# First product copied into the second bank, two bank sums on VectorE instead of five, weight sums on VectorE instead of GpSimd

**Trace summary.** One profiled execution on the slowest core, in us unless ns is written; L12 is line 12 of the kernel. 1 busy time (PEld: TensorE's weight loads), 2 busy tenths in 40 slices (PEclk: granted clock), 3 DMA queues, 4 the chain that ended last, 5 costly groups with the idle time before them and its releaser, 6 DMA issues. The chain is left out here.

```text
span 585.9 us, 8848 instructions
## 1 busy us (share of the span) xinstructions
PE 539.7 (92%) x3280; PEld 470.6 (80%) x3280; DVE 469.9 (80%) x581; ACT 313.9 (54%) x474; POOL 302.9 (52%) x295
## 2 busy tenths in 40 slices
PE   5998998998999998999999999998999888999983
PEld 4886676775788997899889888997898778889972
DVE  4695797678677789988888989768879988888765
ACT  4686766654645544454466545444665454454532
POOL 5589575456250455545484255544843554594413
PEclk8899999899999999999999999999999989999998
DMA  7323201300302311232222202233222022222501
GB/s 257 122 73 109 89 37 36 109 1 0 126 19 84 115 64 65 107 109 109 109 109 108 95 19 104 107 109 109 110 109 79 30 91 107 109 109 109 198 0 72
DMA packets 13722, 53.01 MB, mean 90 GB/s; under 512 B 2160, under 2 KB 2160, under 8 KB 10608
## 3 DMA queue, kind: packets, MB, share of 16 engines
q1 hardware_dynamic: 13680, 52.46, 24.9%
HBM read 50.35 MB, written 2.10 MB: 90 GB/s over the span
## 5 line engine op out<-in xcount | busy, mean ns | idle before, releaser
L469 POOL TENSOR_TENSOR pair_raw<-raw 128x512 f32<-128x512 f32 x24 | 41.3, 1722 | 185.8 <-DMA raw<-in_units 185.8
L536 PE MATMUL bank<-t_hi,pair_hi 128*128 128x256 f32 x276 | 80.1, 290 | 17.5 <-issue 9.9
L1417 DVE TENSOR_TENSOR pair_lo<-pair_raw,pair_hi 128x1024 fp32r<-128x1024 f32 x48 | 80.9, 1685 | 3.0 <-ACT pair_hi L1073 2.3
L1073 ACT ACTIVATE pair_hi<-pair_raw 128x1024 fp32r<-128x1024 f32 x48 | 50.9, 1062 | 57.8 <-POOL pair_raw L471 39.1
L536 PE MATMUL bank<-act_hi,pair_hi 128*128 128x512 f32 (+1 forms) x216 | 78.2, 362 | 0.7 <-ACT dt_row L907 0.5
L536 PE MATMUL bank<-down_hi,g_hl 128*128 128x512 f32 x196 | 77.5, 396 | 0.6 <-DVE g_hl L1464 0.5
L537 PE MATMUL bank<-down_lo,g_hl 128*128 128x512 f32 x196 | 77.3, 394 | 0.0
L538 PE MATMUL bank<-down_hi,g_hl 128*128 128x512 f32 x196 | 77.2, 394 | 0.0
L538 PE MATMUL bank<-t_hi,pair_lo 128*128 128x256 f32 x276 | 77.2, 280 | 0.0
L537 PE MATMUL bank<-t_lo,pair_hi 128*128 128x256 f32 x276 | 77.0, 279 | 0.0
L537 PE MATMUL bank<-act_lo,pair_hi 128*128 128x512 f32 (+1 forms) x216 | 75.1, 348 | 0.0
(11 more groups left out here) (177 smaller groups left out, 1429.4 us busy)
## 6 DMA issues: line engine op xcount, KB each, us to landing
raw<-in_units SPq DMA_DIRECT2D x24, 1024.0 KB, 4.8
down_raw<-in_downs SPq DMA_DIRECT2D x22, 512.0 KB, 5.7
pair_raw<-in_pairs SPq DMA_DIRECT2D x16, 512.0 KB, 3.3
resid<-in_x SPq DMA_DIRECT2D x8, 256.0 KB, 6.0
down_raw<-in_firsts_w SPq DMA_DIRECT2D x8, 256.0 KB, 3.6
out<-resid SPq DMA_DIRECT2D x8, 256.0 KB, 4.6
ln_b<-in_ln SPq DMA_DIRECT2D x2, 256.0 KB, 5.1
down_raw<-in_downs SPq DMA_DIRECT2D x1, 256.0 KB, 5.1
```

Source lines behind the costliest of these rows:

```text
L469: pool.tensor_tensor(total(S1), block(raw, A21), block(raw, A22), ALU.add).then_inc(sums, 1)
L536: pe.matmul(dst, w_hi, m_hi, start=start, stop=False, skip_group_check=shared)
L1073: act.activation(pair_hi[:, part, :, :, :].rearrange("p j k f -> p (j k f)"), pair_raw[:, part, :, :, :].rearrange("p j k f -> p (j k f)") ...
L1417: dve.tensor_tensor(pair_lo[:, part, :, :, :].rearrange("p j k f -> p (j k f)"), pair_raw[:, part, :, :, :].rearrange("p j k f -> p (j k f)"),
```

**Starting point.**

- median of 3 runs: 589.62 us (588.08 to 591.49)
- the profiled execution: 587.64 us, its span 585.9 us
- granted TensorE clock: 0.982 of full speed
- TensorE busy: 539.7 us (92%)
- VectorE busy: 469.9 us (80%)
- ScalarE busy: 313.9 us (54%)
- GpSimd busy: 302.9 us (52%)

**Reference program.**

```python
up = xt @ W_up.T
gate = silu(xt @ W_gate.T)
y = gate * up @ W_down.T
x = layernorm(x + y)
```

**Change tried.** The first product is copied by ScalarE from its bank into the second bank (B_2) instead of into SBUF, and the sixth product accumulates on top of it there, so that B_2 goes through u2, u3 and c21 by accumulation alone. ScalarE copies u2 and the fifth product out; VectorE keeps two sums (c22, c12) and gates in two halves, the first of them straight from B_2. The order of the products is 1, 5, 6, 2, 7, down projection, 3, 4. The four weight sums of a unit move from GpSimd's queue to VectorE's. The split A22 block gets a second buffer, used by odd units, in the SBUF of the two tiles left out. The same `weight_sums` is removed from GpSimd, and the waits on `p3_ps` that stood for the end of a unit become waits on `p4_ps`.

```diff
-        p1s = sb("p1s", [P, 2 * QT])
+        a22_hi = sb("a22_hi", [P, 2, 2, P], F32R)
         u2s = sb("u2s", [P, 2 * QT])
-        u3s = sb("u3s", [P, 2 * QT])
+        a22_lo = sb("a22_lo", [P, 2, 2, P], F32R)
...
+        def raw_split(u, part):
+
+            if part == 0:
+                return raw_hi[:, A11:A22, :, :, :], raw_lo[:, A11:A22, :, :, :]
+            if u % 2:
+                return [t.rearrange("p (s f) k q -> p s f k q", s=1) for t in (a22_hi[:, :, :, :], a22_lo[:, :, :, :])]
+            return raw_hi[:, A22:A21, :, :, :], raw_lo[:, A22:A21, :, :, :]
...
-            def raw_hl(i, f, k):
-                return raw_hi[:, i, f, k, :], raw_lo[:, i, f, k, :]
+            def raw_hl(u):
+                def of(i, f, k):
+                    hi, lo = raw_split(u, i // 2)
+                    return hi[:, i % 2, f, k, :], lo[:, i % 2, f, k, :]
+                return of
...
+                product(u, B_1, raw_hl(u), A11, act_hi[:, half, :, :], act_lo[:, half, :, :], 0, 0, True).then_inc(p1_ps, 1)
+
+            def product5(u, half):
                 pe.wait_ge(sum_lo_s[0], u - PLAIN + 1)
-                if u == PLAIN:
-                    pe.wait_ge(gated_rdy, STEPS)
-                wait(pe, c21_rdy, u - PLAIN)
-                pe.wait_ge(t_lo_s, 2 * (STAGE_OF[u] + 1))
-                product(u, B_2, sum_hl, S2, t_hi[half], t_lo[half], 2, 1, True).then_inc(p6_ps, 1)
-
-            def product5(u, half):
                 wait(pe, c12_rdy, u - PLAIN)
                 if u == PLAIN:
                     pe.wait_ge(h2t_lo, NCH)
+                pe.wait_ge(t_lo_s, 2 * (STAGE_OF[u] + 1))
                 product(u, B_3, sum_hl, S1, t_hi[half], t_lo[half], 0, 0, True).then_inc(p5_ps, 1)
+
+            def product6(u, half):
+
+                pe.wait_ge(p1_rdy, u - PLAIN + 1)
+                product(u, B_2, sum_hl, S2, t_hi[half], t_lo[half], 2, 1, False).then_inc(p6_ps, 1)
+
+            def product2(u, half):
+                product(u, B_1, raw_hl(u), A12, act_hi[:, half, :, :], act_lo[:, half, :, :], 2, 0, False).then_inc(p2_ps, 1)
 
             def product7(u, half):
                 pe.wait_ge(sum_lo_s[1], u - PLAIN + 1)
                 pe.wait_ge(u2_rdy, u - PLAIN + 1)
                 product(u, B_2, sum_hl, S3, t_hi[half], t_lo[half], 0, 1, False).then_inc(p7_ps, 1)
 
-            def product2(u, half):
-                pe.wait_ge(p1_rdy, u - PLAIN + 1)
-                product(u, B_1, raw_hl, A12, act_hi[:, half, :, :], act_lo[:, half, :, :], 2, 0, False).then_inc(p2_ps, 1)
-
-            def product4(u, half):
-                pe.wait_ge(u3_rdy, u - PLAIN + 1)
-                pe.wait_ge(raw_lo_s[1], u - PLAIN + 1)
-                product(u, B_2, raw_hl, A22, t_hi[half], t_lo[half], 2, 0, False).then_inc(p4_ps, 1)
-
             def product3(u, half):
                 pe.wait_ge(c22_rdy, u - PLAIN + 1)
                 product(u, B_3, sum_hl, S4, act_hi[:, half, :, :], act_lo[:, half, :, :], 2, 1, False).then_inc(p3_ps, 1)
+
+            def product4(u, half):
+                pe.wait_ge(raw_lo_s[1], u - PLAIN + 1)
+                product(u, B_2, raw_hl(u), A22, t_hi[half], t_lo[half], 2, 0, False).then_inc(p4_ps, 1)
...
                 product1(u, half)
+                product5(u, half)
                 product6(u, half)
-                product5(u, half)
                 product2(u, half)
                 if ln and k in (2, 3):
                     ln_t(s - 1, 2 * k - 4)
...
                     down(u - 1, 0, CPH if u < UNITS - 1 else CPH // 2)
                 if ln and k in (2, 3):
                     ln_t(s - 1, 2 * k - 3)
+                product3(u, half)
                 product4(u, half)
-                product3(u, half)
...
                 act.wait_ge(p1_ps, u - PLAIN + 1)
-                wait(act, c21_rdy, u - PLAIN)
-                act.activation(p1s[:, cols], B_1[:, cols], ACT.Copy).then_inc(p1_rdy, 1)
+                if u == PLAIN:
+                    act.wait_ge(gated_rdy, STEPS)
+                wait(act, g1_rdy, u - PLAIN)
+                act.activation(B_2[:, cols], B_1[:, cols], ACT.Copy).then_inc(p1_rdy, 1)
+
+            def u2_copy(u):
+
+                cols = slice(0, WIDTH[u] * QT)
+                act.wait_ge(p6_ps, u - PLAIN + 1)
+                wait(act, c12_rdy, u - PLAIN)
+                act.activation(u2s[:, cols], B_2[:, cols], ACT.Copy).then_inc(u2_rdy, 1)
+
+            def p5_copy(u):
+
+                cols = slice(0, WIDTH[u] * QT)
+                act.wait_ge(p5_ps, u - PLAIN + 1)
+                if u == PLAIN:
+                    act.wait_ge(gated_lo, STEPS)
+                wait(act, g_lo_s, u - PLAIN)
+                act.activation(cu[:, 1, cols], B_3[:, cols], ACT.Copy).then_inc(p5_rdy, 1)
 
             def silu_first(u):
                 cols = slice(0, WIDTH[u] * QT)
                 act.wait_ge(p2_ps, u - PLAIN + 1)
                 if u == PLAIN:
                     act.wait_ge(gated_rdy, STEPS)
-                wait(act, g_rdy, u - PLAIN)
+                wait(act, g1_rdy, u - PLAIN)
...
             def g_round(u):
 
-                act.wait_ge(g_rdy, u - PLAIN + 1)
+                act.wait_ge(g1_rdy, u - PLAIN + 1)
+                act.wait_ge(g2_rdy, u - PLAIN + 1)
...
             def round_raw(u, part):
 
+                hi, lo = raw_split(u, part)
                 blocks = (slice(A11, A22), slice(A22, A21))[part]
                 act.wait_ge(raw_in, 16 * (u - PLAIN + 1))
-                wait(act, (p2_ps, p4_ps)[part], u - PLAIN)
-                wait(act, raw_lo_s[part], u - PLAIN)
+                wait(act, (p2_ps, p4_ps)[part], u - PLAIN - part)
+                wait(act, raw_lo_s[part], u - PLAIN - part)
...
-                    act.wait_ge((p5_ps, p3_ps)[part], u - PLAIN)
+                    act.wait_ge((p6_ps, p3_ps)[part], u - PLAIN)
...
                     g_round(u - 1)
                 if s and k == 2:
                     ln_apply(s - 1, 0)
-                    ln_apply(s - 1, 1)
+                u2_copy(u)
+                p5_copy(u)
                 if u in (PLAIN + 2, PLAIN + 3):
                     round_t(1, u - PLAIN - 2)
-                if ln and k in (4, 5):
-                    round_t(s + 1, k - 4)
                 silu_first(u)
                 if ln and k in (2, 3):
                     ln_hi(s - 1, 2 * k - 4)
+                if ln and k in (4, 5):
+                    round_t(s + 1, k - 4)
                 if more:
                     round_raw(u + 1, 0)
                     round_sums(u + 1, 0)
+                    round_raw(u + 1, 1)
                 if s and k == 2:
-                    ln_apply(s - 1, 2)
-                    ln_apply(s - 1, 3)
+                    for i in range(1, CPH):
+                        ln_apply(s - 1, i)
                 down_round(u)
                 if ln and k in (2, 3):
                     ln_hi(s - 1, 2 * k - 3)
-                if more:
-                    round_raw(u + 1, 1)
             silu_second(UNITS - 1)
...
+            def weight_sums(u, part):
+
+                def block(t, i):
+                    return t[:, i, :, :, :].rearrange("p f k q -> p (f k q)")
+
+                def total(i):
+                    return pair_raw[:, i // 2, i % 2, :, :].rearrange("p k q -> p (k q)")
+
+                n = u - PLAIN
+                dve.wait_ge(raw_in, 16 * (n + 1))
+                wait(dve, sum_lo_s[part], n)
+                if n == 0:
+                    dve.wait_ge(plo, U0 + STEPS - 1 + part)
+                if part == 0:
+                    dve.tensor_tensor(total(S1), block(raw, A21), block(raw, A22), ALU.add).then_inc(sums, 1)
+                    dve.wait_ge(sums, 4 * n + 1)
+                    dve.tensor_tensor(total(S2), total(S1), block(raw, A11), ALU.subtract).then_inc(sums, 1)
+                else:
+                    dve.tensor_tensor(total(S3), block(raw, A11), block(raw, A21), ALU.subtract).then_inc(sums, 1)
+                    dve.wait_ge(sums, 4 * n + 2)
+                    dve.tensor_tensor(total(S4), block(raw, A12), total(S2), ALU.subtract).then_inc(sums, 1)
...
-            def sum_u2(u):
-
-                dve.wait_ge(p1_rdy, u - PLAIN + 1)
-                dve.wait_ge(p6_ps, u - PLAIN + 1)
-                wait(dve, c12_rdy, u - PLAIN)
-                dve.tensor_tensor(u2s[:, cols(u)], B_2[:, cols(u)], p1s[:, cols(u)], ALU.add).then_inc(u2_rdy, 1)
-
-            def sum_u3(u):
+            def sum_c22(u):
+
+                dve.wait_ge(p5_rdy, u - PLAIN + 1)
                 dve.wait_ge(p7_ps, u - PLAIN + 1)
-                wait(dve, c22_rdy, u - PLAIN)
-                dve.tensor_tensor(u3s[:, cols(u)], B_2[:, cols(u)], p1s[:, cols(u)], ALU.add).then_inc(u3_rdy, 1)
-
-            def sum_c22(u):
-                dve.wait_ge(p5_ps, u - PLAIN + 1)
-                dve.wait_ge(u3_rdy, u - PLAIN + 1)
-                if u == PLAIN:
-                    dve.wait_ge(gated_lo, STEPS)
```

(86 more changed lines are left out.)

**Forecast.** The prediction took TensorE to set the pace, with about 17 us lost to a late VectorE. It took 15 us as won and gave 1 us back: 589.6 - 14 = 575.6, say 575 us, range 568 to 584.

**Effect.** The edit saved 5.3% of the run time.

The kernel with the change takes 558.44 us (median of 4 runs, 557.51 to 558.9) against 589.37 us: a ratio of 0.947, 95% interval 0.9439 to 0.9501, or 31 us less. The profiled execution has a span of 556.5 us. The prediction said 575 us, 568 to 584: the direction was right, the size half of what came.

The account below looks back on a forecast made before the run.

Parts of the forecast that it names:

- the bottleneck and its releaser: In the unit loop TensorE, busy 92% of the span, sets the pace; its 9.9 us of "issue" waits are for VectorE's sum_c21.
- VectorE's durations: With GpSimd silent, wide pair_lo and raw_lo take 1.21 us each; VectorE ends some 0.7 us lighter per unit.
- the order looser, and the copy hidden: Before the sixth product, gate_first and the copy, about 0.7 + 0.6 us, hide behind two products of about 1.4 us each.
- about 17 us are lost: Between 195 and 570 us TensorE idles 9.9 us at "issue" and 7.1 us behind pair_lo; 15 us taken as won.
- only TensorE's idle time can be won: In the unit loop TensorE sets the pace, so the change can win just its idle time, about 17 us.
- 1 us back for the first unit: The first unit's weight sums now stand in VectorE's queue, which gives back 1 us of the gain.
- The way to the other side: In layer-norm units VectorE falls behind, products wait some 0.4 us more per unit, 10 us: 599 us; slower by over 0.5%: 0.09.

**Why the prediction had the direction right and the size wrong.**

**The main cause of the 31 us.** In the units TensorE was held up by a late VectorE where a product needs a bank, or a low part, that VectorE had not yet dealt with. The change takes these waits away: 20.9 us were shown between 195 and 570 us before, 1.1 us after, and from the first matmul of the units to the last it is 28.9 us less. Most of it comes from the first product standing in the second bank, together with the order that goes with it: with the weight sums left on GpSimd this gave 565.7 us (a ratio of 0.9642), while the weight sums moved alone gave 579.9 us (0.9891), and both 558.4 us (0.947). The order is needed for it: with the sixth product put ahead of the fifth again the kernel took 581.0 us (0.9881), with one wait of 0.8 us on average in 23 units. The lighter VectorE is the smaller part: with its dropped load put back as additions that nobody waits for, the changed kernel took 561.7 us (0.9556). It is another way to the same end, though: with the weight sums left out on all engines and the old banks and order kept, the kernel took 564.3 us (0.961).

**Right: the bottleneck and its releaser.** The prediction said that TensorE sets the pace, and that its eight waits for which the profile names no releaser ("issue", 9.9 us) were for VectorE's sum c21, the last reader of the second bank in a unit. Each of the eight ends 0.10 us behind a c21. After that sum went, one such wait of 0.9 us is left, and it is for another sum (c12, of the third product).

**Right: VectorE's durations.** The prediction expected the wide subtractions to fall from 1.69 and 1.61 to 1.21 us with GpSimd silent, and 0.68 us for a weight sum. They took 1.22 and 0.69 us. VectorE's busy time fell by 23.1 us (469.9 to 446.8), 0.96 us per unit against the forecast 0.7. The Trainium skill, page "SBUF — State Buffer", section "Who interferes with whom", says that a VectorE instruction with two SBUF inputs contends with a GpSimd instruction that reads SBUF, and one with at most one SBUF input, outside the two-port modes, does not. The runs agree: with four idle GpSimd additions in each unit the weight sums (two SBUF inputs) went from 0.69 us each to between 0.98 and 1.41 us on average, while a sum from a bank stayed at 0.68 us.

**Right: the order looser, and the copy hidden.** The chain of gate and copy was said to hide behind two products. In the trace after, the copy ends 0.58 us ahead of the sixth product. One detail came otherwise: the third product's sum (c12) and the second silu were to run under the fourth product, but in the first unit the sum starts at 198.04 us, 0.21 us ahead of that product's last matmul, and the silu at 198.76, behind it. The next unit's first product covers them, and they cost nothing but one wait of 0.9 us, told below.

**Wrong: "about 17 us are lost", of which 15 were taken, and that only TensorE's idle time can be won.** The term was mis-sized in three ways; what the change won in the units is 29 us, and 8.9 us of the 29.4 us by which the span fell were TensorE's busy time.

First, the sum took the two largest rows of waits, 17.0 us, and left 3.9 us in smaller ones, 3.2 of them at the layer norms' transposes. They went too. With the weight sums left out and the old order kept, the waits at the transposes went as well, so neither the new banks nor the new order are needed to end them.

Second, the idle time that the profile shows is less than what a wait costs TensorE. Before the change, timeline of TensorE:

```profile
470.02 0.28 PE L538 MATMUL bank<-act_hi,raw_lo 128*128 128x256 f32 x1
471.85 0.39 PE L536 MATMUL bank<-t_hi,pair_hi 128*128 128x256 f32 x1 [1.55 <-DVE pair_lo L1417]
472.07 0.28 PE L537 MATMUL bank<-t_lo,pair_hi 128*128 128x256 f32 x1
472.20 0.28 PE L538 MATMUL bank<-t_hi,pair_lo 128*128 128x256 f32 x1
```

In a steady stream these matmuls start 0.12 us apart, though each is shown 0.28 us long. Here the starts are 1.83 us apart, so 1.71 us are lost where 1.55 are shown, and the next start comes 0.22 us later, 0.10 more than usual: 0.26 us beyond the idle time. With 28 waits that is an estimate of 7 us (added up wait by wait from the starts it is 6.9 us), and it stands in TensorE's busy time. The run with the sixth product put back ahead of the fifth shows it best, since nearly every unit there has the same wait: shown as 0.76 us, with starts 1.04 us apart (331.99 and 333.03 us) and the next start 0.20 us later, it costs 0.24 us beyond the idle time. That run's span is 22.8 us longer than the changed kernel's (579.3 and 556.5), for 17.9 us more of shown waits (19.7 and 1.8) in 21 more waits; some 1.5 us of the rest is one stretch at a lower clock (granted 0.67 between 490 and 495 us).

Third, a stretch at a lower clock. Behind the waits around 467 and 471 us the kernel before ran one at the lower of TensorE's two levels, 1.2 instead of 2.4 GHz (windows of 5 us; the granted clock is the third column from the right):

```profile
468.00:473.00 5.00, 3.07 (x20) 2.31 (x18) 4.25 (x6) 3.54 (x6) 0.31 (x1) 1.00 0.76 262
473.00:478.00 5.00, 4.92 (x15) 3.93 (x16) 4.86 (x5) 1.76 (x2) 4.92 (x3) 0.66 0.00 2
```

Matmuls of the down projection started 0.43 us apart there instead of 0.23; nine starts took 3.72 instead of 2.07 us, 1.7 us in all. The changed kernel has no such stretch in the windows between 180 and 540 us (granted clock 1.00 in each). That the waits brought the clock down is likely but not shown: behind a wait of 2.17 us at 498 us the granted clock stayed at 1.00.

**Wrong by a little: 1 us back for the first unit.** With its weight sums in VectorE's queue the first unit has a wait of 0.7 us for a low part, at 187 us, and took 13.6 us instead of 13.1; it began 0.5 us earlier, so nothing was given back.

**The way to the other side did not come.** The units with a layer norm were to fall behind; after the change the four with transposes take 16.1 to 16.2 us against 15.3 to 15.4 in most others, and the difference is about the transposes; once only, where VectorE adds four accumulators to the residual ahead of its other work, the sum c12 ended at 473.67 us and the fifth product of the next unit waited 0.9 us for it. How near it was is another matter: with GpSimd loaded beside VectorE the changed kernel took 589.1 us (a ratio of 1.0026), no gain at all.

**What stays open.** Whether the accumulation in the bank would be worth anything in an order wholly like the old one was not run; only the fifth and sixth products were put back. Nor was the other half: the fifth product ahead of the sixth in the old banks, with VectorE's five sums. The second buffer of A22, the third product ahead of the fourth and the new places in ScalarE's queue were not run alone either, so the share of each is not known.

**What to carry to other kernels.**

Price a wait of a pipelined engine by the distance of its starts, not by the idle time that the profile shows: here one microsecond of shown waits was worth 1.5 us of span between before and after (29.4 us for 19.8 us, a stretch at the lower clock included), and 1.3 us between the changed kernel and the run with the sixth product ahead of the fifth (22.8 us for 17.9 us). Where an in-order engine is late, look first for another product that can run between a bank's last reader and its next writer; in the changed kernel it was worth 4.1 points, about as much as relieving VectorE of 42 us in the old order (3.9 points). And an engine with little to do may still cost: idle additions on GpSimd undid a gain of 5.3%.

**What the runs showed that I had not expected.**

Four GpSimd additions per unit, on which nothing depends, cost the changed kernel 5.6 points (ratio 0.947 to 1.0026), above all because they start with the same load that starts VectorE's sums: these took 6.0 us instead of 2.7 in the unit whose timeline is shown above, and from their means some 41 of VectorE's 67.5 us more of busy time are an estimate for them. VectorE could bear 28.5 us of extra work of its own for 0.9 points, but these 67.5 us (514.3 against 446.8) cost everything.
